# Storing the first expert mixture's results by tile and gathering them by token during attention

### What does this kernel compute?

```python
# x: 8 batches x 512 tokens x 128, float32; 8 experts, hidden width 512, top 2; 16 heads of 64
def ffn(x, Wr, br, W1, b1, W2, b2):
    weights, _, mask = router(x, Wr, br, top_k=2)      # softmax over the two best logits
    for e in range(8):
        h = relu(x @ W1[e] + b1[e]); y = h @ W2[e] + b2[e]
        out = out + y * (weights[:, :, e] * mask[:, :, e])[:, :, None]
    return out
x = x + 0.5 * ffn(layernorm(x), ...)
x = x + causal_attention(layernorm(x), W_Q, W_K, W_V, W_O)
x = x + 0.5 * ffn(layernorm(x), ...)
```

### What was edited?

In the first mixture SyncE stores each tile's result as it is to `y_tiles`. VectorE works out for every token the two places of its results there (`find_results`), GpSimd gathers them by token into `xa` and `xc`: batches 0 and 1 at the end of the mixture, the others during attention. At most three of the first mixture's row scatters are underway at a time. The weights are turned between the transposes of the second unit's batches, in three banks in place of four. In attention, the scatters for the second mixture come at steps 4 to 7 of a batch in place of 1 to 4 where there are gathers. The norm of batch 0 starts one tile later and ends before the last tile's result is taken.

```diff
+            def store_tile(n):
+                sp.wait_ge(y_ready, n + 1)
+                sp.dma_start(y_tiles[n * TS:(n + 1) * TS, :].rearrange("(p r) d -> p r d", r=R), y_sb[n % YRING][:, :, :]).then_inc(y_stored[n % YRING], 16)
             for n in range(NT):
                 load_tile(0, n)
-            results_put(0, FIRST_DONE)
-            load_batch(0)
-            results_put(0, NT)
-            load_batch(1)
+                if n >= BEHIND:
+                    store_tile(n - BEHIND)
+            for n in range(NT - BEHIND, NT):
+                store_tile(n)
...
+            def fetch(b, t, k, tiles):
+                pool.indirect_dma_start(
+                    out=(xa, xc)[k][b % 2][:, t, :], out_offset=None, in_=y_tiles[0:tiles * TS, :],
+                    in_offset=bass.IndirectOffsetOnAxis(ap=y_at[:, k, b * QT + t:b * QT + t + 1], axis=0),
+                ).then_inc(ya_loaded[b % 2], 16)
...
                     for k in range(TOP):
-                        put(u, k, t)
-            for n in range(NT):
-                put_results(0, n)
+                        number_put = TOP * (unit_tiles(u).start + t) + k
+                        wait(pool, x_lane[number_put % UNDERWAY], 16 * (number_put // UNDERWAY))
+                        put(u, k, t, x_lane[number_put % UNDERWAY])
+            for b, tiles in ((0, FIRST_DONE), (1, NT)):
+                all_stored(tiles)
+                pool.wait_ge(found, b + 1)
+                for t in range(QT):
+                    for k in range(TOP):
+                        fetch(b, t, k, tiles)
             for i in range(STEPS):
...
+                if s < QT and b + 2 < BATCH:
+                    if s == 0:
+                        pool.wait_ge(xat_ps, b + 1)
+                        wait(pool, joined, b + 1)
+                        pool.wait_ge(found, b + 3)
+                    for k in range(TOP):
+                        fetch(b + 2, s, k, NT)
...
-                if b >= 2 and 1 <= s <= QT:
+                first = PUT_STEP if b + 2 < BATCH else 1
+                if b >= 2 and first <= s < first + QT:
...
+            def find_results(b):
+                link(dve.tensor_tensor(within, slot[0][:, :, tiles], row_f, ALU.subtract))
+                yield
+                link(dve.scalar_tensor_tensor(out=moved[:, :, :], in0=within[:, :, :], scalar=0.0, in1=of_tiles(to_result[:, :]),
+                                              op0=ALU.is_ge, op1=ALU.mult))
+                yield
+                link(dve.scalar_tensor_tensor(out=moved[:, :, :], in0=within[:, :, :], scalar=float(TS), in1=moved[:, :, :],
+                                              op0=ALU.is_lt, op1=ALU.mult))
+                yield
+                link(dve.tensor_reduce(moved_by[:, :], moved[:, :, :], AX.X, ALU.add))
+                yield
+                dve.tensor_tensor(y_at[:, :, tiles], moved_by[:, :], slot[0][:, :, tiles], ALU.add).then_inc(found, 1)
+                yield
...
-                    go_on(work, 3)
+                    pace = 1 if f == 0 and n < NT - 3 else 3
+                    go_on(work, pace)
...
+                    if f == 0 and n == 2:
+                        work = find_all()
                     if f == 0 and n == NT - 3:
+                        finish(work)
+                    if f == 0 and n == NT - 2:
                         work = first_norm()
...
                 take_y(NT - 2)
+                finish(work)
                 take_y(NT - 1)
-                finish(work)
...
+        def weights_beside(g):
+            return range(2 * (g - 3), 2 * (g - 2)) if 3 <= g < 7 else ()
...
                     transpose_rows(g, xr0[:, g * QT:(g + 1) * QT, :], bank[6 + g % 2])
+                    for half in weights_beside(g):
+                        prepare_weights(half)
                     if n > 0:
                         logits(g - 1, bank[5], (n - 1) * QT * EXPERTS)
...
-            for n in range(4):
-                prepare_weights(n)
             for t in (1, 2):
                 order_tiles(0, t, bank[3])
                 list_tiles(0, t, bank[3])
-            for n in range(4, 8):
-                prepare_weights(n)
```

More of the change, by code:

```diff
@@ L75, in macaron_block_kernel @@
     XRING, WRING, YRING = 3, 3, 16
+    BEHIND = 5
+    UNDERWAY = 3
     assert NT % XRING == 0
@@ L196, in macaron_block_kernel @@
         hits = sb("hits", [P, 3, NT])
+        row_f = sb("row_f", [P, NT])
+        to_result = sb("to_result", [P, NT])
+        y_at = sb("y_at", [P, TOP, TILES], i32)
+        within = sb("within", [P, TOP * QT, NT])
+        moved = sb("moved", [P, TOP * QT, NT])
+        moved_by = sb("moved_by", [P, TOP * QT])
         rem = [sb(f"rem{f}", [P, NT]) for f in range(2)]
@@ L216, in macaron_block_kernel @@
         x_slots = [nc.dram_tensor(f"x_slots{f}", [SPARE + TS, ROW], fp32).ap() for f in range(2)]
-        y_rows = [nc.dram_tensor(f"y_rows{f}", [TOP * TOKENS + NT * TS, D], fp32).ap() for f in range(2)]
+        y_tiles = nc.dram_tensor("y_tiles", [NT * TS, D], fp32).ap()
+        y_rows = nc.dram_tensor("y_rows", [TOP * TOKENS + NT * TS, D], fp32).ap()
         out_rows = out.rearrange("b s d -> (b s) d")
@@ L249, in macaron_block_kernel @@
         routed = sem("routed")
-        x_put = [[sem(f"x_put{f}_{b}") for b in range(BATCH)] for f in range(2)]
+        x_lane = [sem(f"x_lane{i}") for i in range(UNDERWAY)]
+        x_put = [sem(f"x_put{b}") for b in range(BATCH)]
         there_ready = sem("there_ready")
@@ L271, in macaron_block_kernel @@
         y_put = [sem(f"y_put{i}") for i in range(YRING)]
+        y_stored = [sem(f"y_stored{i}") for i in range(YRING)]
+        found = sem("found")
         ye_loaded = [sem(f"ye_loaded{b}") for b in range(BATCH)]
@@ L328, in tables, with stored, last_in_place @@
             return f * len(TABLES[0]) + t + 1
-        def y_uses(f, n):
-            return f * len(range(n % YRING, NT, YRING)) + n // YRING + 1
+        def stored(n):
+            return 16 * (n // YRING + 1)
+        def last_in_place(j, tiles):
+            return [n for n in range(tiles) if n % YRING == j][-1]
         def batch_rows(rows, b):
@@ L354, in macaron_block_kernel @@
         XT_BANK, AUX = bank[2], bank[3]
-        WT_BANKS = [bank[0], bank[1], bank[6], bank[7]]
+        WT_BANKS = [bank[0], bank[1], bank[2]]
         H_BANKS = [(bank[0], bank[1]), (bank[4], bank[5])]
@@ L373, in counted @@
             return BATCH - 2 if i == STEPS - 1 else None
-        TURN_STEP, JOIN_STEP, TABLE_STEP = 4, 5, 5
+        def weights_beside(g):
+            return range(2 * (g - 3), 2 * (g - 2)) if 3 <= g < 7 else ()
+        TURN_STEP, PUT_STEP, JOIN_STEP, TABLE_STEP = 4, 4, 5, 5
         def prob_tile(i, h, t):
@@ L421, in load_tile @@
                         blank_ends(f)
-                    for b in TABLES[f][t][2]:
-                        sp.wait_ge(x_put[f][b], SCATTERED)
+                    if f == 0:
+                        puts = TOP * QT * TABLES[f][t][2].stop
+                        for j in range(UNDERWAY):
+                            sp.wait_ge(x_lane[j], 16 * len(range(j, puts, UNDERWAY)))
+                    else:
+                        for b in TABLES[f][t][2]:
+                            sp.wait_ge(x_put[b], SCATTERED)
                 wait(sp, row_taken, c - XRING + 1)
                 sp.dma_start(xg[n % XRING][:, :], x_slots[f][bass.ds(row, TS), :].rearrange("(p r) d -> p (r d)", r=R)).then_inc(xg_loaded[n % XRING], 16)
[L427 to L440, removed]
+            def store_tile(n):
+                sp.wait_ge(y_ready, n + 1)
+                sp.dma_start(y_tiles[n * TS:(n + 1) * TS, :].rearrange("(p r) d -> p r d", r=R), y_sb[n % YRING][:, :, :]).then_inc(y_stored[n % YRING], 16)
             def spread_sums(i):
@@ L468, in _ @@
                 load_tile(1, n)
-            results_put(1, NT)
+            for j in range(YRING):
+                sp.wait_ge(y_put[j], R * stored(last_in_place(j, NT)))
             for b in range(BATCH):
                 for k in range(TOP):
-                    sp.dma_start(ye[b][k], batch_rows(y_rows[1], k * BATCH + b)).then_inc(ye_loaded[b], 16)
+                    sp.dma_start(ye[b][k], batch_rows(y_rows, k * BATCH + b)).then_inc(ye_loaded[b], 16)
             for b in range(BATCH):
@@ L516, in _, with put @@
                                pattern=[[-1, P]], channel_multiplier=1).then_inc(const_ready, 1)
-            def put(u, k, t):
+            def put(u, k, t, done):
                 f = UNITS[u][0]
@@ L522, in put @@
                     out=x_slots[f][:, :], out_offset=bass.IndirectOffsetOnAxis(ap=slot[f][:, k, at_tile:at_tile + 1], axis=0),
-                    in_=rows_of(u)[:, t, :], in_offset=None).then_inc(x_put[f][at_tile // QT], 16)
+                    in_=rows_of(u)[:, t, :], in_offset=None).then_inc(done, 16)
             def join(b):
-                pool.wait_ge(ya_loaded[b % 2], 32 * (b // 2 + 1))
```

(93 more changed lines are left out.)

8 lines of the change are left out of this document (1 added, 7 removed).

### What did one profiled run look like?

The page is one execution under the profiler, slowest core; times in us unless marked ns, Lnnn a source line. Parts: engine busy times, 40 slices in busy tenths (PEclk is TensorE's granted clock), DMA queues, the critical chain, the costliest instruction groups (busy, mean ns, idle before and its releaser), DMA issues.

```text
span 1064.6 us, 24477 instructions
## 1 busy us (share of the span) xinstructions
PE 968.5 (91%) x7676; PEld 808.0 (76%) x7676; DVE 828.4 (78%) x3030; ACT 729.9 (69%) x2016; POOL 301.1 (28%) x329
## 2 busy tenths in 40 slices
PE   2579999979999999999999999999999977999990
PEld 2569999957777777877777777787777757999990
DVE  5477777858789789789789879889888776987764
ACT  2346677557877877878777777777877854667750
POOL 1677777620000002102102102102001102577550
PEclk9989999989999999999999999999999997999995
DMA  9245656320111111111021111111101122565528
GB/s 252 75 133 174 209 172 175 114 61 21 31 44 28 32 41 48 36 42 48 27 51 46 29 42 47 37 31 36 39 22 42 42 68 82 144 197 175 165 87 241
DMA packets 91966, 90.22 MB, mean 85 GB/s; under 512 B 29920, under 2 KB 67328, under 8 KB 91840
## 3 DMA queue, kind: packets, MB, share of 16 engines
q1 hardware_dynamic: 82416, 68.97, 24.3%
q0 software_dynamic: 9088, 19.68, 5.3%
q10 hardware_dynamic: 336, 0.02, 0.0%
HBM read 63.95 MB, written 24.67 MB: 83 GB/s over the span
## 4 chain that ended last, share of the span: by engine, by line
PE 81%; DVE 11%; DMA 2%; SPq 2%; issue 2%; ACT 1%; POOL 0%; POOLq 0%; DVEq 0%; ACTq 0%
PE psum L1421 13%; PE psum L1391 12%; PE psum L1329 10%; PE psum L1298 7%; PE psum L1300 7%; PE psum L1299 7%; PE psum L1402 6%; PE psum L1429 5%; PE psum L1406 5%; PE psum L1410 3%; PE psum L1251 2%; PE psum L1308 1%; SPq L472 1%; DVE arena L1073 1%; PE psum L1244 1%
## 5 line engine op out<-in xcount | busy, mean ns | idle before, releaser
L672 ACT ACTIVATE arena<-arena,neg_max 128x512 f32<-128x512 f32 (+3 forms) x512 | 281.0, 551 | 50.3 <-DVE neg_max L1054 50.3
L1054 DVE CUSTOM_DVE_ANT_0 arena<-psum,causal 128x512 f32<-128x512 f32 (+3 forms) x512 | 224.9, 486 | 27.9 <-PE psum L1391 23.9
L521 POOL DMA_INDIRECT x_slots<-xr,slot x64 | 61.4, 960 | 439.6 <-DVE slot L876 323.0
L537 POOL DMA_INDIRECT y_rows<-y_sb,y_tok x156 | 153.5, 984 | 90.0 <-DVE y_sb L982 51.3
L631 ACT ACTIVATE arena<-psum,b_t 128x256 f32<-128x256 f32 x312 | 122.7, 476 | 45.1 <-PE psum L1300 45.1
L1421 PE MATMUL psum<-arena 128*64 128x512 f32 (+3 forms) x1024 | 152.0, 439 | 0.6 <-DVE arena L1067 0.6
L1329 PE MATMUL psum<-w_sb,arena 128*128 x1248 | 151.9, 275 | 0.0
L1329 PEld LDWEIGHTS psum<-w_sb,arena 128*128 128x128 f32 x1248 | 146.2, 192 | 0.2 <-issue 0.2
L679 ACT ACTIVATE arena<-psum 128x512 f32<-128x512 f32 x128 | 75.5, 590 | 83.3 <-PE psum L1402 83.3
L1421 PEld LDWEIGHTS psum<-arena 128*64 128x64 f32 x1024 | 68.0, 136 | 77.9 <-issue 59.9
L1067 DVE COPY arena<-psum 128x512 f32<-128x512 f32 x128 | 88.4, 690 | 28.5 <-PE psum L1406 27.9
(11 more groups left out here) (205 smaller groups left out, 2136.8 us busy)
## 6 DMA issues: line engine op xcount, KB each, us to landing
w_raw<-in_L_ffn_W_dram SPq DMA_DIRECT2D x78, 256.0 KB
arena<-inv_dram SPq DMA_DIRECT2D x128, 128.0 KB, 2.9
xg<-x_slots SPq DMA_DIRECT2D x78, 144.0 KB
arena<-y_rows SPq DMA_DIRECT2D x32, 256.0 KB, 4.3
x_slots<-blank SPq DMA_DIRECT2D x18, 144.0 KB
y_rows<-y_sb,y_tok POOLq DMA_INDIRECT x156, 2.3
out_dram<-xs SPq DMA_DIRECT2D x8, 256.0 KB, 4.3
x_slots<-arena,slot POOLq DMA_INDIRECT x64, 2.3
```

The source lines that it names most:

```text
L521: pool.indirect_dma_start(out=x_slots[f][:, :], out_offset=bass.IndirectOffsetOnAxis(ap=slot[f][:, k, at_tile:at_tile + 1], axis=0), in_=r ...
L537: pool.indirect_dma_start(out=y_rows[f][:, :], out_offset=bass.IndirectOffsetOnAxis(ap=y_tok[n % YRING][:, r:r + 1], axis=0), in_=y_sb[n % ...
L672: ins = act.activation(prob_tile(i, h, t), prob_tile(i, h, t), ACT.Exp, scale=-1.0, bias=neg_max[i % 2][:, h, t:t + 1], accum_out=row_sum[ ...
L1054: ins = dve.tensor_tensor_reduce(out=prob_tile(i, h, t), in0=score_tile(t)[:, h, :], in1=causal[:, SEQ - (t + 1) * P:SEQ], scale=-1.0, sca ...
```

### What were the times without the change?

| | |
|---|---|
| time, median of 3 runs | 1065.36 us (1062.53 to 1066.52) |
| profiled execution, its own time | 1066.34 us |
| its span | 1064.6 us |
| TensorE (PE) busy | 968.5 us, 91% |
| VectorE (DVE) busy | 828.4 us, 78% |
| ScalarE (ACT) busy | 729.9 us, 69% |
| GpSimd (POOL) busy | 301.1 us, 28% |
| chain of waits | PE 81%, DVE 11%, DMA 2%, SPq 2%, issue 2% |

### What happened to the run time?

About level: a run takes 0.44% more time than it did.

The changed kernel takes 1069.91 us (median of 24 runs, 1065.06 to 1074.3), the kernel before 1064.66 us (24 runs, 1061.98 to 1069.56). The ratio is 1.0044, 95% interval 1.003 to 1.0059: slower by some 5 us, within 0.5%.

The account below looks back on a forecast made before the run. TensorE was taken to set the time where the change acts, so only the stage's two seams and VectorE counted: 2.8 - 4.0 + 1.3 = +0.1, so 1065.4 us. Expected 1065.5 us, 1059.5 to 1071 in 8 cases of 10.

Parts of the forecast that it names:

- front: Second unit's routing to the load needing all its scatters: that tile comes at about 121.2 us, +2.8 in all, 1.5 included.
- VectorE overfull: First mixture's tiles: 40 operations to find results bring VectorE to about 3.5 us against 3.43, +1.3 us over 20 tiles.
- back: End of the first mixture into attention: earlier norm, a freed split and a higher clock, -4.0 us together.
- hardly binds: Row scatters of the first mixture: a limit of three underway hardly matters, three taking 3.8 us and one landing in 2.3.
- The scatters 4 us later: Second unit's scatters: later routing starts them about 4 us later, going out back to back, one in 1.26 us.
- Front seam: Before the first tile: 32 weight transposes end routing 7.0 us later, most of a 6.8 us gap goes, net +1.5.
- relief: First mixture and attention: storing by tile and gathering with GpSimd relieves engines that wait anyway, as TensorE sets the time.
- the wait for a split before the last tile: End of the first mixture: starting batch 0's norm one tile later frees a split that stalled TensorE 0.7 us.
- The norm of batch 0 was to be done before the last result: End of the first mixture: finishing this norm early takes 2.0 of the 4.2 us in which TensorE worked 0.66.
- The clock was to rise: Next 16.6 us after the first mixture: less idle time may keep it above 0.80, up to 2.6 us, counted as 1.3.

### Why was the prediction right in its range and wrong in most of its steps?

The forecast was no change (+0.1 us), at 1065.5 us with a range of 1059.5 to 1071; measured were 1069.91 us, 0.44% or some 5 us over the kernel before. So the range held, narrowly: six more executions of the changed kernel gave 1073.03 us against 1065.56, 0.53% over, and outside the range. That it held is luck in part, since nearly every term was wrong and some of the errors cancelled. The main cause of the loss is the part of the change that the forecast priced at nothing.

| from the first tile's seam to attention's first transpose, us | forecast | recorded trace of after |
|---|---|---|
| front: how much later tile 12's down product starts | +2.8 (for tile 13) | +4.1 |
| VectorE overfull in 20 tiles | +1.3 | 0 |
| back: from there to attention | -4.0 | -1.0 |
| sum | +0.1 | +3.0 |

In a second trace of the changed kernel, of a slower execution, the front is 7.2 us later and the sum +7.4.

**Main cause: the limit of three row scatters underway.** The forecast said that it "hardly binds, three taking 3.8 us", since a scatter landed in 2.3 us. That is the median; the same row gives 4.0 us as the longest, already over the 3.8. Landings of 3.65 to 4.67 us stand in the chain of a trace of the changed kernel, and GpSimd, which issues one scatter in 1.26 us, then stands still: 5.3 us in eight waits. The last scatter goes out at 115.3 us in place of 111.9, tiles 5 and 13, the first of the second and third table, whose loads wait for 40 and for all 64 scatters, come late, and in the pause TensorE's clock falls to 1.2 GHz for part of the next stretch (mean 0.76 from 86 to 96 us, where it was 1.00). (In the recorded trace tile 13 is held up, by the profile, by the clearing of spare rows, which runs late in SyncE's queue; in the second trace and with the limit alone by the last scatter.) The proof is in both directions: the limit alone, put into the kernel before, made it slower by 0.27% (0.1 to 0.44), 1070.47 us against 1067.57; with the limit lifted the changed kernel lost 0.16% (0.0 to 0.31), where it had lost 0.44 and 0.53%, and issued its last scatter at 111.9 us again.

**The scatters 4 us later, about right in size (3.4 and 4.2 measured), wrong in cause.** The forecast laid the delay to the second unit's later routing. But the first unit's scatters keep GpSimd at work until about 61 us, and the second unit's places were known at about 58.5 us before and 60.0 after: the routing did not hold them up. Without the limit the last scatter went out at 111.9 us in the kernel that had its weights turned sooner.

**Front seam, the first tile 1.5 us later by the forecast, 3.5 us sooner in the trace.** The 32 weight transposes were priced at 7.0 us on top of a TensorE busy all the time, from 16 that took 3.52 us. Routing ended only 1.4 us later (50.0 against 48.6 us). From about 40 us on TensorE ran nearly twice as fast: eight products for the router's logits took 0.96 us where they had taken 1.71, and four weight transposes 0.60 us, where the row behind the price makes it 0.88. So the first tile's first product starts at 69.0 us in place of 72.5. But an early first tile makes no early tile 5: its rows are there when the scatters are. There the gain turned into waiting, two waits of 2.35 and 2.69 us, and behind them into a lower clock: between the down products of tiles 3 and 5 the changed kernel lost 6.6 us. Turning the weights sooner alone, put into the kernel before, gave 1066.26 us against 1065.56, no difference.

**Back seam, -4.0 us forecast, about -1 found.** From the down product of tile 12 to attention's first transpose the kernel needs 91.4 us (125.85 to 217.26), before 92.5 (121.79 to 214.24); with storing and gathering alone it is 91.4 as well. Of the three parts of the forecast only the smallest came: the wait for a split before the last tile, priced at 0.7 us and 0.56 in the trace, is gone. The norm of batch 0 was to be done before the last result, for 2.0 us. It was not: its square root is a chain of small operations on VectorE, about 0.2 us each from one start to the next, and ten of them still run after the last result but one is taken (213.52 us), ahead of the normalising (216.00). TensorE waits for it 2.05 us, to the hundredth what it waited before. The clock was to rise, for 1.3 us. In the 16.6 us from each kernel's first transpose on it was 0.79 in both.

**VectorE overfull, +1.3 us forecast, nothing found.** From 128 to 200 us TensorE was busy for all 72 us in both kernels, with 632 and 631 products. The operations are as long as estimated (0.47 to 0.48 us on 312 elements), but VectorE had the room. They run from 81 to 157 us; from 128 to 156 VectorE is busy for 25.58 of 28 us, 3.1 us in a tile of 3.43, where the forecast had 3.5 and the kernel before 2.8 (22.67). Once they are over it does less than before, 30.33 us against 35.22 from 156 to 200. With the gathers alone the kernel took 1066.7 us against 1067.57, the same.

**Why relief brought nothing.** That storing by tile and gathering by token takes work off GpSimd (285.7 us busy against 301.1) and not off TensorE's path was right: the gathers alone measured 0.9998 (0.9977 to 1.0019).

What is not settled: with limit and gathers but the weights as before the kernel lost 0.54% (0.34 to 0.74), with the limit alone 0.27% (0.1 to 0.44). The intervals overlap, and the two were measured beside different executions of the kernel before. That the two harm each other is possible: the traces show a store between the loads of tiles 5 and 6 and of tiles 13 and 14, which follow each other by 2.2 to 2.9 us in every kernel with stores and by 1.7 to 2.0 in every kernel without, just where the changed kernel's TensorE waits for them. What that costs in time no run measured by itself; a kernel with its stores in another queue was not run. The loss of the changed kernel with the limit lifted, 0.16% (0.0 to 0.31), is not clear of noise either.

### What carries over to other kernels?

A limit on transfers underway is to be set by the longest landing under load and not by the median: at 1.26 us for a scatter, landings of over 4 us need more than three. (Three cost time and eight did not; nothing between was run.) Before work is brought forward, look for the next point at which the stream waits for something of its own pace; what is won ahead of it turns into idle time, which on TensorE can cost clock too. And a stage that is full by its busy time may be slow by its clock: compare the time of the same small instruction with that in a dense stretch before pricing additions to it.

### What did the runs show of the hardware?

Adding products made TensorE faster. Between 36 and 48.6 us it did 61 instructions in 12.6 us before, and 86 in 11.57 us after. It is so in all four traces of kernels with the weight transposes there (85 or 86 instructions in 11.26 to 11.80 us), and in none of the four without (61 or 62 in 12.6 us). Before, from 40.27 us:

```profile
40.27 1.71 PE L1251 MATMUL psum<-wr_sb,xt 128*128 128x8 f32 x8
```

After, between weight transposes:

```profile
41.88 0.60 PE L1385 MATMUL psum<-ident,arena 128*128 128x128 f32 x4
...
43.27 0.96 PE L1342 MATMUL psum<-wr_sb,xt 128*128 128x8 f32 x8
```

The factor is that between the two clock levels elsewhere in these traces: the split products follow each other at 0.21 us where the granted clock is 0.50 and at 0.12 us where it is 1.00. The 16 weight transposes of the kernel before, at 55.83 us, take 3.52 us, 0.22 us each, at a reading of 1.00; four in the changed kernel take 0.60 us. But the granted clock reads 1.00 in both kernels here, so that this is the clock is inferred from the durations and not shown. The Trainium skill, page "TensorE: Matmul & The Clock Gate", section "Part 1: The HAM clock gate", says that throttled is the default state and that activity lifts it; the durations agree with a clock that was low until the transposes came between the small products, but the granted clock of the profile does not show it. So the means over the whole span (0.972, 0.966, 0.959) are not to be compared to the last digit: by the durations, slow products of the kernel before are counted in them at 1.00.

The scatters' landings spread widely under load: 2.3 us at the median of the kernel before, 4.67 in the chain above, and up to 5.06 in the kernel with limit and gathers. The Trainium skill, page "Perfetto Trace Analysis", warns, in its section "DMA Instruction — HWDGE (DVE, Sync)", that the final semaphore update waits for the confirmed write and can be late "especially when the write target is HBM". That section is on transfers issued otherwise than from GpSimd; these scatters come from GpSimd, write to DRAM, and agree with it in kind; which part of a long landing is the confirmation and which the queue behind the loads of weights, no run here tells apart.

Within the first mixture's tiles the same kernel lost the clock at different places in two executions: behind tile 5 in one, behind tiles 5 and 13 in the other, with spans of 1064.5 and 1072.7 us. One trace of each kernel would have shown no difference at all (1064.6 and 1064.5), where 24 runs of each show 5 us.
